# A fused attention and int8-weight FFN layer: the zero-point subtraction moved to ScalarE, and the weight loads issued two steps ahead

## The diff under test

The three subtractions leave VectorE and become `activation(Copy, bias=-128)` on ScalarE. Loads and subtractions are put into functions: blocks 0 and 1 are queued ahead of the loop, block hb+2 behind the work of block hb. The 16 one-row matmuls at the end of a column group are gone. In the first block of a column group each matmul waits for its own bank and not for all eight.

```diff
-            for hb in range(NHB):
+            def gu_load(hb, p=p):
                 j = hb % 2
                 def f(pool, p=p, hb=hb, j=j):
...
+                    wt(pool, prev_sub.get(("wg", j)))
+                    wt(pool, prev_sub.get(("wu", j)))
                     s_wg[j].inc(pool.dma_start(out=wgT[:, j * D:(j + 1) * D], in_=wg_in[hb]), 16)
                     s_wg[j].inc(pool.dma_start(out=wuT[:, j * D:(j + 1) * D], in_=wu_in[hb]), 16)
...
-                    s_dve.inc(dve.tensor_scalar(wgT[:, j * D:(j + 1) * D],
-                                                wgT[:, j * D:(j + 1) * D],
-                                                128.0, None, ALU.subtract))
...
+                def fs(act, hb=hb, j=j, wgT=wgT, _t_ld=_t_ld, _t_pw=_t_pw,
+                       _t_ps=prev_sub.get(("wg", j))):
+                    wt(act, _t_ld)
+                    wt(act, _t_pw)
+                    wt(act, _t_ps)
+                    return act.activation(wgT[:, j * D:(j + 1) * D], wgT[:, j * D:(j + 1) * D],
+                                          AF.Copy, bias=-128.0)
...
+            gu_load(0)
+            gu_load(1)
+            for hb in range(NHB):
+                j = hb % 2
...
+                if hb + 2 < NHB:
+                    gu_load(hb + 2)
...
+            wd_load(0, 0)
+            wd_load(0, 1)
             for e4 in range(4):
                 for hb in range(NHB):
...
-                            for ti in range(8):
+                        for ti in range(8):
+                            if hb == 0:
                                 wt(t, pd_banks[ti].freed)
...
-                                           start=(hb == 0), stop=False)
+                                           start=(hb == 0), stop=(hb == NHB - 1))
+                        s_pe.inc(ins)
                         if hb == NHB - 1:
                             for ti in range(8):
-                                t.matmul(pd_banks[ti].p[:, :],
-                                         rowH[:, ti * 128:(ti + 1) * 128], neg128[:, :],
-                                         start=False, stop=False)
-                                ins = t.matmul(pd_banks[ti].p[:, :],
-                                               rowL[:, ti * 128:(ti + 1) * 128], neg128[:, :],
-                                               start=False, stop=True)
...
+                    nhb = hb + 2
...
+                    if ne4 < 4:
+                        wd_load(ne4, nhb)
```

More of the change, by code:

```diff
@@ L768, in build_nc @@
         t_down_ev = {}
+        prev_sub = {}
         t_gu = {}
@@ L865, in f, with fs @@
                         wt(pool, t_xb2_all)
+                    if p > 0 and hb < 2:
+                        wt(pool, t_down_ev[p - 1])
+                    wt(pool, prev_sub.get(("wg", j)))
+                    wt(pool, prev_sub.get(("wu", j)))
                     s_wg[j].inc(pool.dma_start(out=wgT[:, j * D:(j + 1) * D], in_=wg_in[hb]), 16)
                     s_wg[j].inc(pool.dma_start(out=wuT[:, j * D:(j + 1) * D], in_=wu_in[hb]), 16)
+                _t_ld = s_wg[j].tok if False else None
                 blk.gpsimd(f)
                 _t_ld = s_wg[j].tok
-                def f(dve, p=p, hb=hb, j=j, _t_ld=_t_ld):
-                    wt(dve, _t_ld)
-                    dve.wait_ge(s_dve.h, s_dve.n)
-                    s_dve.inc(dve.tensor_scalar(wgT[:, j * D:(j + 1) * D],
-                                                wgT[:, j * D:(j + 1) * D],
-                                                128.0, None, ALU.subtract))
[L877 to L882, removed]
+                _t_pw = t_gu.get((p, hb - 2)) or t_gu.get((p - 1, NHB - 2 + hb))
+                def fs(act, hb=hb, j=j, wgT=wgT, _t_ld=_t_ld, _t_pw=_t_pw,
[5 more added lines that the diff above has]
+                                          AF.Copy, bias=-128.0)
+                t1 = da_emit(fs)
+                prev_sub[("wg", j)] = t1
+                def fs(act, hb=hb, j=j, wuT=wuT, _t_ps=prev_sub.get(("wu", j))):
+                    wt(act, _t_ps)
+                    return act.activation(wuT[:, j * D:(j + 1) * D], wuT[:, j * D:(j + 1) * D],
+                                          AF.Copy, bias=-128.0)
+                t2 = da_emit(fs)
+                prev_sub[("wu", j)] = t2
+                t_wgld[hb] = t2
+            gu_load(0)
+            gu_load(1)
+            for hb in range(NHB):
+                j = hb % 2
                 for tc in range(2):
@@ L953, in build_nc, with wd_load, f, fs @@
             t_v2spst = {}
+            def wd_load(e4, hb, p=p):
+                j = hb % 2
+                def f(pool, p=p, e4=e4, hb=hb, j=j):
+                    prev = t_dpe.get((p, e4, hb - 2)) or t_dpe.get((p, e4 - 1, NHB - 2 + hb)) \
+                        or t_dpe.get((p - 1, 3, NHB - 2 + hb))
+                    wt(pool, prev)
+                    if e4 == 0 and hb < 2:
+                        wt(pool, t_gu[(p, NHB - 1)])
+                        wt(pool, t_hmid[(p, NHB - 1, 1)])
+                        if p > 0:
+                            wt(pool, t_outst[(p - 1, 7)])
+                    wt(pool, prev_sub.get(("wd", j)))
+                    if e4 == 0 and hb < 2:
+                        wt(pool, prev_sub.get(("wg", j)))
+                        wt(pool, prev_sub.get(("wu", j)))
+                    s_wd[j].inc(pool.dma_start(out=wdT[:, j * 512:(j + 1) * 512],
+                                               in_=wd_in[e4, hb * 128:(hb + 1) * 128, :]), 16)
+                blk.gpsimd(f)
+                _t_ldd = s_wd[j].tok
+                _t_pwd = t_dpe.get((p, e4, hb - 2)) or t_dpe.get((p, e4 - 1, NHB - 2 + hb)) \
+                    or t_dpe.get((p - 1, 3, NHB - 2 + hb))
+                _t_pwd2 = (t_gu.get((p, NHB - 1)) if (e4 == 0 and hb < 2) else None)
+                def fs(act, j=j, wdT=wdT, _t_ldd=_t_ldd, _t_pwd=_t_pwd, _t_pwd2=_t_pwd2,
+                       _t_ps=prev_sub.get(("wd", j)), _t_ps2=prev_sub.get(("wu", j)),
+                       _t_ps3=prev_sub.get(("wg", j))):
+                    wt(act, _t_ldd)
+                    wt(act, _t_pwd)
+                    wt(act, _t_pwd2)
+                    wt(act, _t_ps)
+                    wt(act, _t_ps2)
+                    wt(act, _t_ps3)
+                    return act.activation(wdT[:, j * 512:(j + 1) * 512],
+                                          wdT[:, j * 512:(j + 1) * 512], AF.Copy, bias=-128.0)
+                t_wdld[(e4, hb)] = da_emit(fs)
+                prev_sub[("wd", j)] = t_wdld[(e4, hb)]
+            wd_load(0, 0)
+            wd_load(0, 1)
             for e4 in range(4):
@@ L956, in build_nc @@
                     j = hb % 2
[L958 to L979, removed]
                     def f(t, p=p, e4=e4, hb=hb, j=j):
@@ L990, in f @@
                                            wdT[:, j * 512:(j + 1) * 512],
-                                           start=(hb == 0), stop=False)
+                                           start=(hb == 0), stop=(hb == NHB - 1))
+                        s_pe.inc(ins)
                         if hb == NHB - 1:
                             for ti in range(8):
-                                t.matmul(pd_banks[ti].p[:, :],
-                                         rowH[:, ti * 128:(ti + 1) * 128], neg128[:, :],
-                                         start=False, stop=False)
-                                ins = t.matmul(pd_banks[ti].p[:, :],
-                                               rowL[:, ti * 128:(ti + 1) * 128], neg128[:, :],
-                                               start=False, stop=True)
-                                pd_banks[ti].used = s_pe.inc(ins)
-                        else:
-                            s_pe.inc(ins)
+                                pd_banks[ti].used = (s_pe, s_pe.n)
                         t_dpe[(p, e4, hb)] = s_pe.tok
                     blk.tensor(f)
+                    nhb = hb + 2
+                    ne4 = e4
+                    if nhb >= NHB:
+                        nhb -= NHB
+                        ne4 += 1
+                    if ne4 < 4:
+                        wd_load(ne4, nhb)
                 t_dpe[(p, e4)] = s_pe.tok
```

## The program it belongs to

```python
x = layernorm(x + attn(x, ...))                 # sliding-window attention, kept as it is
# FFN: D = 2048, HID = 5632, weights are int32 tensors holding 0..255
def qlinear(x, wq, scale):
    W = (wq.astype(float32) - 128.0) * scale[:, None]
    return einsum('bsd,hd->bsh', x, W)
gate = silu(qlinear(x, wq_gate, s_gate))
up   = qlinear(x, wq_up, s_up)
x = layernorm(x + qlinear(gate * up, wq_down, s_down))
```

## Baseline

| | |
|---|---|
| median time (3 runs) | 6121.51 us (6121.23 to 6134.25) |
| profiled execution | 6123.8 us, slowest core's span 6122.3 us |
| span of the eight cores | 6069.2 to 6122.3 us |
| PE / DVE / ACT / POOL busy | 3928.1 / 1608.1 / 390.0 / 304.0 us |
| gate/up stages, 2707 to 3609 and 4450 to 5355 us | granted TensorE clock 0.83, DMA share 0.27 and 0.28 |
| down stages, 3609 to 4220 and 5355 to 5965 us | granted TensorE clock 0.89 and 0.91, DMA share 0.34 |
| chain that ended last | PE 56%, DVE 19%, DMA 15%, issue 7% |

### One profiled run, no edit

How to read it: one execution, slowest core, us unless ns; L and a number is a source line. 1 busy time by engine, 2 the same in 40 slices (tenths; PEclk the granted TensorE clock), 3 DMA queues, 4 the chain that set the end, 5 groups by cost and what they waited for, 6 DMA issues and landing times.

```text
span 6122.3 us, 44750 instructions; the slowest of 8 cores (6069.2 to 6122.3 us)
## 1 busy us (share of the span) xinstructions
PE 3928.1 (64%) x15256; PEld 1502.5 (25%) x15256; DVE 1608.1 (26%) x2604; ACT 390.0 (6%) x647; POOL 304.0 (5%) x577
## 2 busy tenths in 40 slices
PE   2486776877877453348888876663178888865660
PEld 1121222322322121113333322221033333322220
DVE  6423333233233213332222211112422222211113
ACT  0011111111111100000000000000000000000000
POOL 0000000000000000000000001110000000011110
PEclk9987887887887676658888888887578888899895
DMA  2201001001000453332322223333332323233333
GB/s 82 56 10 34 19 11 28 18 12 27 18 12 13 76 120 113 113 103 48 55 48 55 48 38 52 52 63 78 137 55 48 55 48 55 42 42 60 44 60 139
DMA packets 210608, 335.22 MB, mean 55 GB/s; under 512 B 112452, under 2 KB 157509, under 8 KB 196565
## 3 DMA queue, kind: packets, MB, share of 16 engines
q0 software_dynamic: 82400, 180.46, 18.4%
q1 hardware_dynamic: 127990, 151.90, 7.6%
HBM read 458.20 MB, written 54.53 MB: 84 GB/s over the span
## 4 chain that ended last, share of the span: by engine, by line
PE 56%; DVE 19%; DMA 15%; issue 7%; ACT 1%; DVEq 1%; another core or an unknown queue 0%; SPq 0%; ACTq 0%; POOLq 0%; POOL 0%
PE p_gu L897 24%; DMA wdTt<-wd 8%; PE p_sc L452 4%; PE p_wo L699 4%; PE p_gu L988 4%; PE p_sc L464 4%; PE p_sc L500 4%; DVE rowBt L586 4%; PE p_sc L546 2%; DVE statst L292 2%; DMA r2tt<-r2sp 2%; DMA xrest<-x 2%; PE p_srow L1126 2%; PE p_sc L549 2%; PE p_s L988 2%
## 5 line engine op out<-in xcount | busy, mean ns | idle before, releaser
L897 PE MATMUL p_gu<-xn2ht,wgTt 128*128 128x512 bf16 x2816 | 880.3, 483 | 341.7 <-DVE wuTt L878 341.7
L988 PE MATMUL p_gu<-wdTt,hmidt 128*128 128x512 bf16 x1408 | 406.6, 415 | 455.7 <-DVE wdTt L975 455.0
L897 PE MATMUL p_gu<-xn2ht,wuTt 128*128 128x512 bf16 x2816 | 636.5, 379 | 0.0
L897 PEld LDWEIGHTS p_gu<-xn2ht,wgTt 128*128 128x128 bf16 x2816 | 328.5, 119 | 878.5 <-issue 710.0
L927 DVE TENSOR_SCALAR gust<-p_gu,sutt 128x512 f32<-128x512 f32 x176 | 132.1, 751 | 1385.5 <-PE p_gu L897 1385.5
L975 DVE TENSOR_SCALAR wdTt<-wdTt 128x512 bf16<-128x512 bf16 x352 | 104.1, 296 | 1019.0 <-DMA wdTt<-wd 1017.7
L699 PE MATMUL p_wo<-woTt,aott 128*128 128x512 bf16 x1024 | 230.4, 389 | 217.0 <-DMA aott<-aosp 178.7
L897 PEld LDWEIGHTS p_gu<-xn2ht,wuTt 128*128 128x128 bf16 x2816 | 275.7, 98 | 332.1
L988 PEld LDWEIGHTS p_gu<-wdTt,hmidt 128*128 128x128 bf16 x1408 | 126.6, 103 | 721.1 <-issue 648.6
L565 ACT ACTIVATE p_sbt<-p_sc 128x512 bf16<-128x512 f32 x352 | 208.5, 597 | 1428.4 <-PE p_sc L549 1428.4
L600 PE MATMUL p_rbc<-rowHt,ones_rowt 1*128 1x512 bf16 x64 | 37.1, 580 | 408.2 <-DVE rowLt L593 408.2
(11 more groups left out here) (112 smaller groups left out, 3012.5 us busy)
## 6 DMA issues: line engine op xcount, KB each, us to landing
wgTt<-wg POOLq DMA_DIRECT2D x88, 512.0 KB, 5.2
wuTt<-wu POOLq DMA_DIRECT2D x88, 512.0 KB, 7.1
wdTt<-wd POOLq DMA_DIRECT2D x352, 128.0 KB, 2.9
r2tt<-r2sp SPq DMA_DIRECT2D x32, 1024.0 KB, 6.5
xtilet<-x SPq DMA_DIRECT2D x16, 1024.0 KB, 5.5
aott<-aosp SPq DMA_DIRECT2D x32, 512.0 KB, 4.1
woTt<-wo POOLq DMA_DIRECT2D x8, 2048.0 KB, 31.4
xrest<-x SPq DMA_DIRECT2D x16, 1024.0 KB, 6.8
```

The source lines that it names most:

```text
L897: ins = t.matmul(bank.p[:, :], wsl[:, j * D + dc * 128:j * D + (dc + 1) * 128], xn2h[:, dc * 1024 + tc * 512:dc * 1024 + (tc + 1) * 512], ...
L988: ins = t.matmul(pd_banks[ti].p[:, :], hmid[:, hb * 1024 + ti * 128:hb * 1024 + (ti + 1) * 128], wdT[:, j * 512:(j + 1) * 512], start=(hb ...
```

## On the chip

Run time went down by 7.9%.

| | before | after |
|---|---|---|
| median time | 6127.88 us (10 runs) | 5630.63 us (9 runs) |
| ratio after to before | | 0.9206 (95% interval 0.9185 to 0.9227) |
| span of the slowest core in the profile | 6122.3 us | 5654.9 us |
| gate/up, first to last matmul start, pass 1 and 2 (median of the cores) | 895.9 and 894.7 us | 611.8 and 610.3 us |
| down, the same | 594.4 and 587.5 us | 635.1 and 635.6 us |

The kernel became 7.9% faster. The two gate/up stages gave 568 us, the two down stages took 89 us back, and nothing else moved by more than 4 us. The stage lengths are worked out from the starts of the matmuls in the traces of all eight cores. They are medians and do not add up exactly: the stages sum to some 475 us less, the median core's span fell by 468 us and the slowest core's time by 490 us.

What follows compares the result with a forecast made beforehand. TensorE, with a hole in every block, was taken to limit gate/up, and each buffer's cycle to pace down. 6121 - 588 + 25 = 5558 us, stated as 5570 because some blocks would miss the narrow fit; range 5500 to 5720.

Steps and rivals of the forecast that it cites:

- The main cause: Gate/up: VectorE's subtraction behind its last multiply idles TensorE 3.69 us a block; moving it cuts 20.5 us to 13.8.
- The narrow fit: Gate/up: issue, landing and two Copies, 12.9 us, then a 0.7 us silu, barely fit the other buffer's 13.8 us block.
- The full clock over a whole stage: Gate/up: with the hole gone, TensorE's clock was expected at 1.00; shown before only for stretches of some 60 us.
- The rival that would have made the kernel slower: Gate/up: TensorE not granted full clock over 600 us; at 0.50 a block takes 27.3 us, kernel 6745; slower 0.06.
- Gate/up, 568 us and not 588: Gate/up: hole gone and clock at 1.00 save 88 x 6.7 = 588 us.
- Down, 89 us lost and not 25: Down: ScalarE's longer operation adds 53 us, some 30 us come back; net +25 us.
- some 30 us come back at the ends of the column groups: Down: removed one-row matmuls (16 x 0.215 us, eight times, 27 us) and finer bank waits give back some 30 us.

## Afterwards

### Why the prediction was right

The forecast was 5570 us (its sum 5558), with a range of 5500 to 5720; about 5630 were measured. The mechanism held. By the medians of the stages, gate/up gave 20 us less than the forecast had and down lost 64 us more; the time itself lies 72 us above the sum.

**The main cause, right.** The kernel went from about 6120 to 5630 us because TensorE no longer waits in the gate/up stage: 20.48 us a block became 13.82 us, and two passes of 44 blocks gave 568 us. Before, the weights had landed, but their subtraction stood in VectorE's in-order queue behind the last multiply of the block before. These lines of the kernel before show it:

```profile
3195.73 0.53 POOL L867 DMA_DIRECT2D wuTt<-wu  x1 [0.20 <-issue]
...
3215.11 0.75 DVE L927 TENSOR_SCALAR gust<-p_gu,sutt 128x512 f32<-128x512 f32 x1 [5.01 <-PE p_gu L897]
...
3215.97 0.69 DVE L932 TENSOR_TENSOR hmidt<-gust 128x512 bf16<-128x512 f32 x1
...
3216.77 0.69 DVE L874 TENSOR_SCALAR wgTt<-wgTt 128x2048 bf16<-128x2048 bf16 x1
3217.57 0.69 DVE L878 TENSOR_SCALAR wuTt<-wuTt 128x2048 bf16<-128x2048 bf16 x1
```

The load, issued at 3195.73, lands after some 7.1 us; its subtraction starts at 3217.57, when VectorE is through with the last up bank and the gate weights. That left TensorE idle for 3.69 us, after which it ran 13 to 14 matmuls at the lower clock, 0.427 us each instead of 0.216. The hole itself is 3.7 us of the 6.7 and the clock about 2.9.

**What did it was the place in the queue.** The forecast took the move to ScalarE and the earlier place together. Tried apart, the earlier place with VectorE still doing the work gives all of it (gate/up 609 us per pass, 5614 us), while ScalarE at the old place leaves a hole of 1.34 us in each block (674 us per pass, 5756 us). So either half would have made the kernel faster. What the place is worth depends on the engine: 895 - 609 = 286 us a pass on VectorE, and 674 - 611 = 63 us a pass on ScalarE, whose last operation ahead of the subtraction, the silu, is ready 3.45 us earlier than VectorE's multiply. The new place has a price on ScalarE: there the silu that frees a bank stands behind the two subtractions and so waits for their load too. Without it the room in a block would be 1.55 us (3130.71 - 3129.16) and not 0.97.

**The narrow fit, right, and with some more room than forecast.** In the changed kernel issue, landing, two Copies and one silu had to fit into the 13.8 us of the other buffer's block. From the start of a block (3116.89 us in the trace), when the buffer of the one before has just come free, to the end of the silu (3129.74) it is 12.85 us, and 0.97 us are left. The forecast had 13.6 us with the silu (12.9 + 0.7); the Copies, put at no more than 2.4 us each, took 1.91 and 1.89. The Trainium skill, ScalarE: Activation LUTs, "What ACT_TABLE_LOAD costs", gives 186 ns + 0.833 ns per element for an activation with immediate scale and bias, an estimate of 1892 ns for 2048 elements and 613 ns for 512; the trace has 1910 and 1893, and 629 ns. The same page, "Table sets: the hidden batching unit", says that copy is in every set. The trace agrees: there are seven table loads in the whole kernel, before and after, two of them at a silu and none at a Copy.

**The full clock over a whole stage, right.** The rival that would have made the kernel slower, a TensorE not granted its full clock when busy without holes, did not come about: 609.86 of 612 us busy at granted clock 1.00. The trace of before had shown 1.00 for 60 us without a hole, of which the forecast's rows print one window of 10 us.

**Gate/up, 568 us and not 588: a count that was off.** The forecast took 6.7 us for each of 88 blocks. A hole stands only between two blocks, 43 times a pass, which makes 86 x 6.66 = 573 us. The last block of a pass gives 2.8 us more, since its matmuls now run at the full clock from the start. Some 10 us of this are lost again: the first block of a pass follows a wait for the first weights and still runs 7 to 13 matmuls at the lower clock (its step takes 15.3 to 16.5 us), and now and then a block misses the narrow fit by 0.1 to 1.1 us, as the forecast had said some would.

**Down, 89 us lost and not 25: the term that was mis-sized.** Here each buffer's cycle (matmuls, issue, landing, subtraction) has no room, as forecast. Two terms of it were off.
- The forecast let the cycle grow by 0.30 us, the difference of the two operations, and put all else at nothing, which made 53 us. It grew by 0.53 us. The operation is 0.63 us against 0.30, the ScalarE operation starts 0.31 us after a landing where VectorE's starts after 0.17 us, and the issue comes 0.05 us later. Over 320 steps at 0.27 us this is 86 us. With the down subtraction alone put back on VectorE the step is 3.18 us, the same as the 3.14 of before within 0.04, and the kernel takes 5540 us.
- The forecast had some 30 us come back at the ends of the column groups; it was 7 us (six ends inside the passes, 26.31 to 25.18 us each). The forecast counted the 16 one-row matmuls as time on the path. They ran beside the eight evictions, which take 12 us because each store must free one of two staging buffers. Put back alone, the matmuls cost about 0.3 us a group end, not 3.4.

Together this is 79 us, and the first steps of the two stages add some 4. The mean of the six cores with all records is 82 us, the difference of the medians of all eight 89 us.

The step of the forecast that failed is thus the sum for down: it took the later start of the ScalarE operation as nothing, and it read an instruction's own time off as path time at a point where another chain ended last. Two slips in its numbers did no harm: 48 matmuls in 10 us are 3.33 us for 16 and not 3.45, though 3.45 is what gate/up shows, and 53 - 30 is 23 and not 25.

### What to carry to other kernels

An operation in an in-order queue can start no earlier than the last wait ahead of it; before moving work to another engine, look whether the same work two operations earlier in the same queue is free of the wait. A short operation inside a load-to-use cycle that has no room costs its full time, so there the engine with the shortest operation and the quickest start is the one to take, even when another is idle. The two best halves found here, the earlier place on VectorE in gate/up and VectorE in down, were not run together. Time of removed instructions counts only if nothing else ends later at that point.

### What the runs showed of the hardware

- A hole of 1.34 us in every 15.3 us of gate/up left the granted clock at 1.00 in every block but the first of a pass. Holes of 3.69 us in every 20.5 us brought it to 0.50 for the next 13 to 14 matmuls in nearly every block (504 of the 528 that six cores' traces hold). A hole of about a third of the length thus cost less than a quarter of the time (1.5 us against 6.7 us a block). In the down stage of the changed kernel, where holes of 1.2 to 3.2 us come every one or two steps, the granted clock of 20 us inside a group lay between 0.83 and 1.00; which of these holes brought it down was not worked out.
- For the same in-place bf16 subtraction in SBUF, ScalarE takes 1.91 us and VectorE 0.69 us at 128x2048, 0.63 and 0.30 us at 128x512.
- From the landing of a 128x512 weight tile to the start of the operation that waits for it, VectorE took 0.17 us and ScalarE 0.31 us (1920 steps each); whether ScalarE's longer list of waits is the reason was not tried.
